# One table for logarithm and exponential, and a layer's tail moved into a recurrence, in a four-layer kernel

## The edit

Every norm of layers 1 to 3 replaces the dummy logarithm by an explicit load of a table set that holds both logarithm and exponential (`LN_EXP`, the set that layer 0's norm already uses). In layer 1's front that load stands ahead of the wait for the variance, and the order of logarithms and exponentials is changed: both logarithms of the second factor, both of its exponentials, and then the first factor's. The first batch's mamba loads the set once ahead of its softplus. The second batch's tail of layer 1 is advanced in the recurrence of the first batch's layer 2, group 1, once after each of the four steps c (VectorE once more after them), and no longer in the attention of group 0.

```diff
+LN_EXP = "natural_log_exp_and_others"
-LATER = {5: "T1", 6: "T1", 7: "T1", 8: "T1", 9: "T1"}
+LATER = "T1"
...
# TensorE and ScalarE, layer2_rec(g), in the loop over c
                         if c >= 1:
                             states_of(c - 1)
+                        if now[1] == 0 and g == 1:
+                            advance(LATER)
...
# VectorE, layer2_rec(g), in the loop over c
                         grow(c)
                         for a in range(2):
                             weigh(c, a)
+                        if now[1] == 0 and g == 1:
+                            advance(LATER)
+                    if now[1] == 0 and g == 1:
+                        advance(LATER)
...
# TensorE, ScalarE and VectorE, layer2_att(g), in the loop over m
-                        if now[1] == 0 and g == 0 and m in LATER:
-                            advance(LATER[m])
...
# ScalarE, logs(l, g)
-                    after()
-                    fn(called[:], mean[:, 0:1], ACT.Ln).then_inc(*step())
+                    nc.scalar.preload_act_table_set(LN_EXP)
                     after(("var", l, g))
                     fn(rs[:, g], psum("var", l, g)[:], ACT.Ln, bias=EPS).then_inc(*step("var", l, g, "read"))
...
# ScalarE, front()
                     for g in range(G):
                         square(1, g)
-                    yield
-                    after()
-                    fn(called[:], mean[:, 0:1], ACT.Ln).then_inc(*step())
+                    nc.scalar.preload_act_table_set(LN_EXP)
+                    yield
                     for g in range(G):
                         act.wait_ge(*at("var", 1, g))
-                        fn(sq[:, g], psum("var", 1, g)[:], ACT.Ln, bias=EPS * EPS_RMS, scale=1 + EPS_RMS).then_inc(*step())
+                        fn(sq[:, g], psum("var", 1, g)[:], ACT.Ln, bias=EPS * EPS_RMS, scale=1 + EPS_RMS).then_inc(
+                            *step("rms log", g))
+                    for g in range(G):
+                        act.wait_ge(*at("rms log", g))
+                        fn(sq[:, g], sq[:, g], ACT.Exp, scale=-0.5).then_inc(*step("rs2", g))
+                    for g in range(G):
                         fn(rs[:, g], psum("var", 1, g)[:], ACT.Ln, bias=EPS).then_inc(*step("var", 1, g, "read"))
                     after()
-                    for g in range(G):
-                        fn(sq[:, g], sq[:, g], ACT.Exp, scale=-0.5).then_inc(*step("rs2", g))
...
# ScalarE, mamba(g), ahead of the softplus
+                    if not g and not now[1]:
+                        nc.scalar.preload_act_table_set(LN_EXP)
                     act.wait_ge(*at("dt", g))
...
# ScalarE, entry2()
-                    after()
-                    fn(called[:], mean[:, 0:1], ACT.Ln).then_inc(*step())
+                    nc.scalar.preload_act_table_set(LN_EXP)
```

More of the change, by code:

```diff
@@ L221, in four_layers @@
         neg_a = sb("neg_a", [ST, 2])
-        called = sb("called", [P, 1])
         xs = sb("x", [P, B, T])
@@ L1157, in norm0 @@
                 def norm0():
-                    nc.scalar.preload_act_table_set("natural_log_exp_and_others")
+                    nc.scalar.preload_act_table_set(LN_EXP)
                     for n in range(B):
```

## The program it belongs to

```python
for l in range(4):
    xn = layernorm(x)                        # x - mean, times rsqrt(var + 1e-5)
    x = x + mixer[l](xn) * silu(ffn[l](xn))

# layer 1 mixer: a state-space recurrence over time
x_inner, res = split(xn @ W_in + b_in)
x_inner = silu(x_inner)
delta = softplus(x_inner @ W_dt + b_dt)      # log(1 + exp(.))
a = exp(-exp(A_log) * mean(delta))
state = a * state + (x_inner @ W_xp + b_xp)
s = (sum(state) * x_inner * silu(res)) @ W_out + b_out + xn * D
# layer 1 feed-forward: xn normalized again (rms), a shared MLP plus the top 2 of 8 experts

# layer 2 mixer: gated key/value recurrence over time, then attention over its states
# layer 3 mixer: causal attention; feed-forward: top 2 of 16 small experts
```

## Baseline

| what | value |
|---|---|
| median of 3 runs | 797.95 us (797.85 to 804.82) |
| profiled execution, its own time | 801.22 us |
| span of that execution in the profile | 799.4 us |
| mean granted TensorE clock | 0.933 of full |
| TensorE busy | 700.4 us (88%) |
| VectorE busy | 420.7 us (53%) |
| ScalarE busy | 376.7 us (47%) |
| GpSimd busy | 183.6 us (23%) |
| table loads on ScalarE | 25, 32.1 us, 1283 ns each |
| shares of the chain that ended last | PE 69%, DVE 9%, ACT 9%, issue 6%, POOL 5% |

### Its profile

The page is one execution under the profiler, slowest core; times in us unless marked ns, Lnnn a source line. Parts: engine busy times, 40 slices in busy tenths (PEclk is TensorE's granted clock), DMA queues, the critical chain, the costliest instruction groups (busy, mean ns, idle before and its releaser), DMA issues.

```text
span 799.4 us, 12658 instructions
## 1 busy us (share of the span) xinstructions
PE 700.4 (88%) x4303; PEld 456.7 (57%) x4303; DVE 420.7 (53%) x950; ACT 376.7 (47%) x863; POOL 183.6 (23%) x189
## 2 busy tenths in 40 slices
PE   6997979896998999877968799998988968899896
PEld 2874524796775667545745544455756745645353
DVE  2936622562355254476527666656545425746654
ACT  5215564632575534553456452452465456553331
POOL 2000280045361006543203500000126102600000
PEclk9858889998999999988989999999999987999999
DMA  8700030265442111000000000000000000000000
GB/s 315 278 1 0 11 111 24 79 186 182 130 132 93 63 41 54 27 1 1 2 0 2 1 0 1 14 1 14 2 1 2 2 1 0 2 0 1 14 1 13
DMA packets 24237, 36.05 MB, mean 45 GB/s; under 512 B 2856, under 2 KB 14992, under 8 KB 23664
## 3 DMA queue, kind: packets, MB, share of 16 engines
q1 hardware_dynamic: 21200, 28.04, 10.5%
q0 software_dynamic: 2976, 7.21, 3.1%
HBM read 26.00 MB, written 9.18 MB: 44 GB/s over the span
## 4 chain that ended last, share of the span: by engine, by line
PE 69%; DVE 9%; ACT 9%; issue 6%; POOL 5%; DMA 1%; DVEq 0%; ACTq 0%; SPq 0%; POOLq 0%
PE bank L546 64%; ACT arena L1115 5%; POOL arena L2407 2%; POOL slots_in L2341 2%; ACT L1115 2%; POOL arena L2415 1%; PE bank L891 1%; ACT rs L1115 1%; PE bank L982 1%; DVE bank L2124 1%; DVE arena L2127 1%; PE bank L841 1%; DMA x<-in_x 1%; DVE arena L2256 1%; ACT sq L1115 0%
## 5 line engine op out<-in xcount | busy, mean ns | idle before, releaser
L1115 ACT ACTIVATE arena<-bank 128x512 f32<-128x512 f32 (+7 forms) x238 | 134.1, 567 | 189.7 <-PE bank L546 91.6
L546 PE MATMUL bank<-arena 128*64 128x128 f32 (+7 forms) x1088 | 142.5, 344 | 3.9 <-ACT arena L1115 3.6
L546 PE MATMUL bank<-arena,w 128*128 128x512 f32 (+2 forms) x272 | 128.7, 594 | 12.2 <-ACT arena L1115 8.9
L1115 ACT ACTIVATE arena<-bank,arena 128x128 f32<-128x128 f32 (+1 forms) x244 | 87.8, 387 | 94.7 <-PE bank L546 51.6
L546 PEld LDWEIGHTS bank<-arena 128*64 128x64 f32 (+4 forms) x1088 | 101.5, 178 | 46.3 <-issue 21.6
L546 PE MATMUL bank<-arena,work 128*128 128x128 f32 x624 | 93.6, 286 | 6.0 <-DVE arena L2014 4.1
L546 PE MATMUL bank<-xn_b,w 128*128 128x512 f32 (+1 forms) x192 | 91.6, 600 | 4.4 <-DVE arena L2256 3.1
L546 PEld LDWEIGHTS bank<-arena,work 128*128 128x128 f32 x624 | 82.4, 198 | 16.9 <-issue 15.1
L546 PEld LDWEIGHTS bank<-arena,w 128*128 128x128 f32 (+1 forms) x272 | 47.8, 198 | 53.0 <-issue 32.3
L2407 POOL TENSOR_TENSOR arena<-arena 128x512 f32<-128x512 f32 x32 | 33.3, 1039 | 114.5 <-DVE arena L2137 113.9
L546 PEld LDWEIGHTS bank<-xn_b,w 128*128 128x128 f32 (+1 forms) x192 | 34.8, 190 | 42.5 <-issue 29.2
(11 more groups left out here) (212 smaller groups left out, 935.5 us busy)
## 6 DMA issues: line engine op xcount, KB each, us to landing
work<-in_ew SPq DMA_DIRECT2D x46, 256.0 KB, 2.9
slots_in<-work SPq DMA_DIRECT2D x2, 1472.0 KB, 17.7
arena<-slots_in SPq DMA_DIRECT2D x10, 256.0 KB, 3.4
slots_out<-arena POOLq DMA_DIRECT2D x10, 256.0 KB, 2.9
w_ew<-in_ew SPq DMA_DIRECT2D x1, 2048.0 KB, 11.8
w<-in_p SPq DMA_DIRECT2D x1, 1840.5 KB, 10.0
w<-in_p SPq DMA_DIRECT2D x1, 1297.0 KB, 10.8
w<-in_p SPq DMA_DIRECT2D x1, 1092.0 KB
```

Source lines behind the costliest of these rows:

```text
L546: return nc.tensor.matmul(o, lhsT, rhs, start=start, stop=stop, skip_group_check=True)
L1115: return nc.scalar.activation(o, i, f, bias=bias, scale=scale, **kw)
```

## Measured

Run time went down by 3.1%.

| | before | after |
|---|---|---|
| time, median | 799.23 us (797.85 to 804.82, 4 runs) | 776.19 us (770.19 to 778.98, 4 runs) |
| profiled execution, its own time / span | 801.22 / 799.4 us | 777.15 / 775.4 us |
| mean granted TensorE clock | 0.933 | 0.948 |
| TensorE busy | 700.4 us | 690.1 us |
| ScalarE busy | 376.7 us | 371.5 us |

The ratio is 0.9691, with a 95% interval of 0.9656 to 0.9727: 24.7 us less.

The account below looks back on a forecast made before the run. Waits run mostly through TensorE in recurrences, through ScalarE, VectorE and GpSimd in attention and layer entries. 9 + 7.5 = 16.5 us, about 1 perhaps lost, takes 797.95 to 782.5 us; range 776 to 790, 8 times in 10.

Parts of the forecast that it names:

- the move: Layer 1's tail leaves the first batch's first attention, saving 11.1 us; the recurrence grows by 1.8; net 9 us.
- the tables: Table loads leave the chain in the first mamba, fronts and entries: 2.6 and 7 us, less returned loads; net 7.5 us.
- about 1 might be lost: Of the 16.5 us sum, about 1 us may be lost to waits that another engine takes over.
- less 1.5 to 2: Taken off for tanh loads of 1.28 us: hidden ahead of the first attention's exponentials, probably exposed ahead of the first mamba.
- the preload ahead of the softplus: In the first batch's mamba one preload serves all four calls, replacing three successive loads of 1.28 us: 2.6 us.
- the two fronts: Each loses one load and the dummy call from the chain, about 1.4 us each, within a 7 us term.
- the norms of layers 2 and 3: First entry to layer 2 and two group 0 entries to layer 3 save about 1.4 us each, within 7 us.
- TensorE's waits of 4.12 and 4.25 us: In the first attention TensorE waited this long for VectorE's weighted rows, before transposes of 0.71 and 1.11 us.
- 1.34 us of idle time: ScalarE's idle time ahead of the first attention's exponentials, claimed to hide a tanh load of 1.28 us.
- The other side: Moved tail stalls the recurrence by 4.12 and 4.25 us, eight tanh loads exposed, saved loads hidden: about 800 us.

Follow-up runs that it names:

- the move alone: The kernel before with only layer 1's tail moved from the first attention to the recurrence, tables as before: 790.96 us, ratio 0.989.
- the front alone: The kernel before with only layer 1's front edited (early load of the shared table, new order of logarithms and exponentials): ratio 0.9921.
- the tables alone: The kernel before with all table changes, the second batch's tail left in the first attention: 787.04 us, ratio 0.9863.

## Looking back

### Why the prediction was wrong on the size and right on the way

The forecast was 16.5 us, 9 for the move and 7.5 for the tables, of which about 1 might be lost, so 782.5 us with a range of 776 to 790. (Its own prices for the tables, 2.6 and 7 less 1.5 to 2, give 7.6 to 8.1, a little over its 7.5.) The change took 24.7 us (21.8 to 27.5).

**Main cause.** Two parts of like size did it. The tail of layer 1, taken out of an attention whose engines wait for one another and put into a recurrence that TensorE fills alone, was worth 8.8 us alone (5.7 to 12.0); the table loads taken from ScalarE's path were worth 11.0 us alone (7.4 to 14.7). In the profile, 11.0 us left the attention and 0.9 came back in the recurrence, and 9.5 us left layer 1, of which up to 2.0 may be the clock's: with the move alone a stretch of layer 1 whose code was unchanged took that much less. The step that failed is the term for the tables, 7.5 us, through its prices: 2.6 us for the preload ahead of the softplus, which measured 6.1 alone, 2.8 us for the two fronts, which measured 6.3, and 4.2 us for the norms of layers 2 and 3, which measured 0.9. Beside it the clock, which moved with the change, had no term at all. The two halves alone add up to 19.8 us; whether the other 4.9 us are an effect of both together or noise stays open.

**The move: right in size, the reason half right.** The forecast read the tail's price off the same attention of the other batch, 50.5 against 39.4 us, and charged 1.8 us to the recurrence. Measured were 11.0 less and 0.9 more. I had named TensorE's waits of 4.12 and 4.25 us as the cause. From the attention's first mask copy to the first key/value eviction of the recurrence behind it, it took 50.1 us before and 39.2 after. With the transposes moved behind each step's scores, and all else as before, 4.9 of these 10.9 us went; with the weighing alone left in the attention, 6.5 us stayed. So VectorE's weighing is itself on the attention's path, by delaying the next steps' masks and reciprocals, and TensorE's in-order wait adds to it. About half of each price is the slower clock behind the waits: TensorE's busy time fell by 3.0 us of the 4.9, and was 3.1 us higher of the 6.5.

**The tables: the wrong places.** The forecast gave 2.6 us to the one preload ahead of the softplus. Alone it gained 6.1 us (3.7 to 8.6): a loaded set stays until another is needed, so it also served the second batch's front, where two further loads of 1.28 us vanished and the way to the router's exponential fell from 16.2 to 13.4 us. The forecast counted one load per front; the front's edit alone gained 6.3 us (3.5 to 9.1), where the forecast had 2.8 for both. From the last square to the router's exponential it took 10.5 us before and 6.4 with this edit alone in the first batch (8.0 in the whole change), and 16.2 and 13.3 in the second. And the forecast gave 4.2 us to the three norms of layers 2 and 3, which alone gained 0.9 us (-1.3 to 3.1). There the tanh load gave part of it back: 1.28 us right behind a product at the entry to the second attention, and in the first attention, where 1.34 us of idle time was to hide it, the stretch grew by 1.1 us. Front and preload take the same two loads off the second batch's front, so their gains should overlap; in the times, 13.3 us singly and 11.0 together, this is not resolved. Nor is the whole: the interval for all tables just reaches 7.5 us, so it is the prices of the parts that are shown to be wrong.

**The clock: no term.** TensorE does the same work in both kernels, yet was busy 10.3 us less (700.4 and 690.1 us), and the mean granted clock rose from 0.933 to 0.948. A part of this is a consequence: with waits of 4 us gone the attention's clock rose from 0.86 to 0.96. Another part is chance. In the last attention the same 261 matmuls took 36.24 us at a clock of 0.83 and 32.03 at 0.92, and from first to last mask copy it lasted 25.0 us in before and 21.9 in after; kernels whose code there is the same as before's also showed 21.9 (the move alone) and 25.0 (the front alone). It was 21.9 to 22.0 in ten of the fourteen traces and 24.9 to 25.0 in the other four. Over single runs the clock orders the times: before took 794.8 to 795.2 us at 0.940 to 0.942, but for one run of 799.2, and mostly 801 to 802.5 at 0.931 to 0.933, about 0.8 us for each 0.001; after took 770.19 at 0.958 and 778.98 at 0.943. Where the mean clocks nearly meet, at 0.942 and 0.943, the two kernels are 16 us apart, which is the forecast's sum; the same comparison for the tables alone, 785.4 to 787.2 at 0.944 and 794.8 to 795.0 at 0.942, gives 8 to 10 us. The equal mean does not make the clock equal at each place, so this is a hint, and with terms mis-sized in opposite ways it does not vindicate the sum. How the 24.7 us divide between work taken off the path and clock gained stays open. That the clock costs real time is shown at one place: with four unused matmuls in the gaps of a norm, the four passes behind them took 1.98 us in place of 3.78, and the stretch from the recurrence to the next attention fell from 37.7 to 35.8 us (37.6 to 34.9 in the other batch).

**The other side** that the forecast named, 800 us from a stalled recurrence and exposed tanh loads, did not come: the rows lay ready, the transposes waited for nothing, and the exposed tanh loads cost less than the loads saved.

### What to carry to other kernels

Move latency-bound side work into a stage that one engine fills alone, and ask of each of its operations what its engine does next: VectorE's 5 us of weighing cost 6.5 in an attention, half of it through the clock, and the whole tail under 1 in a recurrence. Follow a table set past the stage that loads it, up to the next call that needs another; that tells which loads vanish and where the new one lands. Where a norm leaves TensorE idle for 3 us, sum with a clock of one half behind the gap, and if fillers are used, size them by the measured length of a pass.

### What the runs showed of the hardware

- A load that is put in on account of a call stands behind the call's wait, so it is exposed after idle time: [2.69 <-PE] and then 1.28 us. An explicit load ahead of the wait runs in the idle time.
- A product of 512 columns in fp32 is two passes of about 0.44 us at full clock, 0.88 us in all, and the trace counts it as two matmuls.
- A switch of table sets cost 1.30 us from the end of one instruction to the start of the next (390.23 to 391.53), nearly all of it the load of 1.28.
- TensorE idle for 3.23 and then 1.67 us at a norm came back at a clock of 0.50; with the gaps filled down to 0.65 and 0.78 us it stayed at 1.00.
- Kernels with the same code in a stage differed there by 3.1 us from trace to trace (21.9 and 25.0 us for one attention), and by 2.0 us in a stretch of layer 1, so single profiles can't size effects of 3 us.
